# Two attentions with eight values per head: heads in 32-row quadrants, stacks made once per layer

### What does this kernel compute?

```python
# layer 0, on the modulated norm x of 2 x 512 rows; H = 16, hd = 8
qkv = (x @ Wqkv).reshape(b, t, 3, H, hd).transpose(2, 0, 3, 1, 4)
scores = jnp.einsum('bhqd,bhkd->bhqk', q, k) * hd ** (-0.5)
scores = jnp.where(causal, scores, -jnp.inf)
attn = jax.nn.softmax(scores, axis=-1)
out = jnp.einsum('bhqk,bhkd->bhqd', attn, v)
# layer 2; NH = 16, DH = 8
q = (xm @ Wq + bq).reshape(B, S, NH, DH)
k = (xm @ Wk + bk).reshape(B, S, NH, DH)
v = (xm @ Wv + bv).reshape(B, S, NH, DH)
w = jax.nn.softmax(jnp.einsum('bqhc,bkhc->bhqk', q / DH, k), axis=-1)
y = jnp.einsum('bhqk,bkhc->bqhc', w, v).reshape(B, S, H)
```

### What does the change do?

Each head gets a 32-row quadrant of its own: in a stack, rows 32j to 32j+23 hold the three eight-row parts of head j, and the last eight rows hold a row for the maximum. The stacks of all groups are stored once to DRAM and loaded once into tiles that hold all eight groups; group 0 is made directly by a projection with replicated weights. The matmuls of the maxima and scores read 24 or 25 rows of one quadrant (row tiles), two heads side by side. The loop's unit becomes two heads, unrolled; maxima are turned by accumulating bf16 matmuls onto a copy of the query stack, and one ScalarE copy writes the result. The modulation matmuls of later layers move behind the first unit of the first attention. Cut to its core:

```diff
-        k_stack = sb("k_stack", [P, 2, T], F16)
-        q_max = sb("q_max", [96, 2, T], F16)
+        q_st = sb("q_st", [P, NGRP, T], F16)
+        k_st = sb("k_st", [P, NGRP, T], F16)
         q_exp = sb("q_exp", [P, 2, T], F16)
-        k_head = sb("k_head", [P, 2, GH, T], F16)
+        split0 = sb("split0", [P, 2, T], F16)
-        neg_max = sb("neg_max", [P, 2, KT, VW])
+        neg_max = sb("neg_max", [P, 2, KT, 2 * VW], BF16)
...
+            def pe_direct(self, pe):
+                pe.wait_ge(ln_out, self.norm.count(0))
+                pe.wait_ge(rep_made, 6 * self.n + 6)
+                for i in range(2):
+                    nc.tensor.matmul(ps[:, i, :], w_rep[:, self.n, i, :, :, :].rearrange("p j q d -> p (j q d)"), xm[:, 0, :],
+                                     start=True, stop=True).then_inc(self.dir_ps.sem, 1)
...
+            def sp_store(self, sp, b):
+                for i, parts in enumerate(((q_hi, q_lo, q_hi), (k_hi, k_hi, k_lo))):
+                    sp.wait_ge(*self.hi_ready.at(2 * b + i + 1))
+                    sp.wait_ge(*self.lo_ready.at(2 * b + i + 1))
+                    for part, tile in enumerate(parts):
+                        sp.dma_start(stacked[self.layer][i, b, :, part, :, :], tile[:, b, :]).then_inc(self.stored[b].sem, 16)
...
+                dst = ps[:, (0, 1, 0, 1, 6, 0, 1, 6)[n], 0:self.seen[t]]
+                rows = slice(VW * j, VW * j + 3 * DH)
+                last = nc.tensor.matmul(dst, q_st[rows, i, t * P:(t + 1) * P], k_st[rows, i, 0:self.seen[t]],
+                                        start=True, stop=not self.causal)
...
+            def pe_turn(self, pe, u):
+                i, p = divmod(u, 2)
+                half = slice(2 * VW * p, 2 * VW * (p + 1))
+                pe.wait_ge(*self.max_taken.at(8 * u + 8))
+                if u:
+                    pe.wait_ge(*self.max_in.at(u))
+                nc.tensor.matmul(ps[half, 6, :], ident16[:, half], q_st[:, i, :], start=True, stop=False)
                 for t in range(KT):
-                    last = nc.tensor.transpose(ps[0:VW, 6, t * P:(t + 1) * P], neg_max[:, s, t, :], ident[:, :])
-                last.then_inc(max_turned, 1)
+                    last = nc.tensor.matmul(ps[half, 6, t * P:(t + 1) * P], neg_max[:, u % 2, t, :], ident_max[:, :],
+                                            start=False, stop=(t == KT - 1))
+                last.then_inc(self.max_turned.sem, 1)
...
+                for k in self.batches[e]:
+                    off = self.start[k] - self.start[self.batches[e][0]]
+                    for h in range(2):
+                        j = 2 * p + h
+                        rows = slice(VW * j, VW * j + 3 * DH + 1)
+                        dst = ps[:, 2 + 2 * (m % 2) + h, off:off + self.width[k]]
+                        last = nc.tensor.matmul(dst, k_st[rows, i, k * P:(k + 1) * P], q_exp[rows, i % 2, T - self.width[k]:T],
+                                                start=True, stop=not self.causal)
...
+            def pe_unit(self, pe, u):
...
+                maxima(0)
+                maxima(1)
+                self.pe_turn(pe, u)
+                maxima(2)
+                maxima(3)
+                values(0)
+                self.pe_scores(pe, u, 0)
+                self.pe_scores(pe, u, 1)
+                maxima(4)
+                maxima(5)
+                values(1)
+                self.pe_scores(pe, u, 2)
+                maxima(6)
+                maxima(7)
+                if self.ne == 4:
+                    self.pe_scores(pe, u, 3)
...
-            def dve_keys(dve, i, s, uses, j, reuse):
-                if j == 0:
-                    dve.wait_ge(loaded[s], uses * 32 + 64)
-                if reuse:
-                    dve.wait_ge(score_ps, i * 8 - 16 + 2 * j + 2)
-                nc.vector.tensor_scalar(k_head[:, s, j, :], k_stack[:, s, :], headmask[:, j:j + 1], None,
-                                        ALU.mult).then_inc(k_made, 1)
...
+            def act_unit(self, act, u):
+                i, p = divmod(u, 2)
+                half = slice(2 * VW * p, 2 * VW * (p + 1))
+                act.wait_ge(*self.max_turned.at(u + 1))
+                nc.scalar.copy(q_exp[half, i % 2, :], ps[half, 6, :]).then_inc(self.max_in.sem, 1)
...
+            def sp(self, sp):
+                def load(n, b, g0, g1):
+                    for i, st in enumerate((q_st, k_st)):
+                        src = stacked[self.layer][i, b, GH * g0:GH * g1].rearrange("(g j) q d t -> (j q d) g t", j=GH)
+                        sp.dma_start(st[:, NG * b + g0:NG * b + g1, :], src).then_inc(self.loaded[n].sem, 16)
+                sp.wait_ge(pad_stored, 16 * 8)
+                self.proj.sp_store(sp, 0)
+                self.proj.wait_stored(sp, 0)
+                load(0, 0, 1, 2)
+                load(1, 0, 2, NG)
+                self.proj.sp_store(sp, 1)
+                self.proj.wait_stored(sp, 1)
+                load(2, 1, 0, 1)
+                load(3, 1, 1, NG)
```

More of the change, by code:

```diff
@@ L323, in setup_dve @@
             nc.vector.tensor_copy(cols[:, 0:NFIRST], ps[:, 7, 0:NFIRST]).then_inc(cols_ready, 1)
+            parts = ident[:, :].rearrange("p (j q d) -> p q j d", j=GH, q=4)
+            nc.vector.tensor_scalar(ident_max[:, :], ident[:, :], 1.0 / MAXC, None, ALU.mult).then_inc(rep_ready, 1)
+            for i in range(2):
+                nc.vector.reduce_sum(part_col[:, i:i + 1], parts[:, 1 + i, :, :], mybir.AxisListType.XY).then_inc(rep_ready, 1)
+            nc.vector.reduce_sum(pad_col[:, 0:1], parts[:, 3, :, 0], AX_X).then_inc(rep_ready, 1)
+            nc.vector.reduce_sum(pad_col[:, 1:2], ident[:, :].rearrange("p (a d) -> p d a", d=DH)[:, 0, :], AX_X).then_inc(rep_ready, 1)
+            dve.wait_ge(rep_ready, 5)
+            dve.wait_ge(pad_made, 1)
+            dve.wait_ge(const_made, 1)
+            nc.vector.tensor_scalar(pad_rows[:, 1, :], pad_rows[:, 0, :], pad_col[:, 1:2], MAXC, ALU.add, ALU.mult).then_inc(pad_made, 1)
+            nc.vector.tensor_scalar(rep_b[:, 0, 1:2], pad_col[:, 0:1], MAXC, None, ALU.mult).then_inc(rep_ready, 1)
             for b in range(NB):
@@ L543, in dve, with __init__, at @@
                         behind(dve, b)
+        class Line:
+            def __init__(self, sem, base):
+                self.sem, self.base = sem, base
+            def at(self, n):
+                return self.sem, self.base + n
+        dir_sems = [sem("dir_ps"), sem("dir_hi"), sem("dir_ready")]
+        qk_sems = [sem("qk_ps"), sem("hi_ready"), sem("lo_ready")]
+        v_sems = [sem("v_ps"), sem("v_ready")]
+        stored_sems = [sem(f"stored{b}") for b in range(NB)]
+        loaded_sems = [sem(f"loaded{n}") for n in range(4)]
+        group_sems = [sem("v_made"), sem("pv_done"), sem("out_free")]
+        max_sems = [sem("max_ps"), sem("max_taken")]
+        turn_sems = [sem("max_turned"), sem("max_in")]
+        exp_sems = [sem("score_ps"), sem("exp_done")]
         class Projections:
@@ L549, in __init__ @@
                 self.layer, self.norm, self.w, self.bias = layer, norm, (wq, wk, wv), (bq, bk)
[L550 to L589, removed]
@@ new lines, in pe_keys, with pe_values @@
+            def pe_keys(self, pe, b, i):
+                pe.wait_ge(ln_out, self.norm.count(b))
+                nc.tensor.matmul(ps[:, self.qk_bank[b][i], :], self.w[i], xm[:, b, :], start=True, stop=True).then_inc(self.qk_ps.sem, 1)
+            def pe_values(self, pe, b):
+                for k in range(KT):
+                    last = nc.tensor.matmul(ps[:, self.v_bank[b], k * P:(k + 1) * P], xm[:, b, k * P:(k + 1) * P], self.w[2],
+                                            start=True, stop=True)
+                last.then_inc(self.v_ps.sem, 1)
@@ new lines, in act_direct, with act @@
+            def act_direct(self, act):
+                act.wait_ge(rep_ready, 6)
+                if self.n:
+                    act.wait_ge(mods_done, 6)
+                for i in range(2):
+                    act.wait_ge(*self.dir_ps.at(i + 1))
+                    nc.scalar.activation(split0[:, i, :], ps[:, i, :], ACT.Identity, scale=part_col[:, i:i + 1],
+                                         bias=rep_cb[:, self.n, i:i + 1]).then_inc(self.dir_hi.sem, 1)
+            def act(self, act, b):
+                for i, hi in enumerate((q_hi, k_hi)):
+                    act.wait_ge(*self.qk_ps.at(2 * b + i + 1))
+                    nc.scalar.activation(hi[:, b, :], ps[:, self.qk_bank[b][i], :], ACT.Identity,
+                                         bias=self.bias[i]).then_inc(self.hi_ready.sem, 1)
+                act.wait_ge(*self.v_ps.at(b + 1))
+                nc.scalar.copy(v_all[:, b, :, :, :].rearrange("p g k n -> p k g n"),
+                               ps[:, self.v_bank[b], :].rearrange("p (k g n) -> p k g n", k=KT, g=NG)).then_inc(self.v_ready.sem, 1)
@@ new lines, in dve_direct, with dve @@
+            def dve_direct(self, dve):
+                for i, st in enumerate((q_st, k_st)):
```

(227 more changed lines are left out.)

318 lines of the change are left out of this document (134 added, 184 removed).

### What does the profiler show before the change?

One profiled execution on the slowest core, in us unless ns is written; L12 is line 12 of the kernel. 1 busy time (PEld: TensorE's weight loads), 2 busy tenths in 40 slices (PEclk: granted clock), 3 DMA queues, 4 the chain that ended last, 5 costly groups with the idle time before them and its releaser, 6 DMA issues.

```text
span 633.3 us, 9225 instructions
## 1 busy us (share of the span) xinstructions
PE 576.0 (91%) x2920; PEld 226.1 (36%) x2920; DVE 372.0 (59%) x678; ACT 335.4 (53%) x463; POOL 157.2 (25%) x131
## 2 busy tenths in 40 slices
PE   5888899989998689999997969999999999999997
PEld 3544444423342222222222424333333333333333
DVE  5676676423652688878812176666676666666220
ACT  3234555645505236666682645666556666655434
POOL 9200000200000000000020204455554455555400
PEclk9879999999999869999999989999999999999999
DMA  6630000000000130000000014222222221221001
GB/s 212 183 110 27 32 19 25 2 0 1 0 0 1 44 106 20 23 29 23 19 1 12 1 50 104 72 51 71 63 76 63 64 62 50 59 63 28 0 1 33
DMA packets 31501, 28.47 MB, mean 45 GB/s; under 512 B 4820, under 2 KB 30213, under 8 KB 31477
## 3 DMA queue, kind: packets, MB, share of 16 engines
q1 hardware_dynamic: 28868, 22.86, 12.9%
q0 software_dynamic: 1120, 3.61, 1.8%
q10 hardware_dynamic: 1488, 1.70, 0.8%
HBM read 10.91 MB, written 3.67 MB: 23 GB/s over the span
## 4 chain that ended last, share of the span: by engine, by line
PE 67%; DVE 11%; DMA 8%; ACT 7%; issue 4%; SPq 3%; DVEq 0%; ACTq 0%
PE ps L1151 11%; DMA q_max<-split 7%; DVE neg_max L733 5%; PE ps L680 5%; PE ps L1115 5%; PE ps L641 5%; PE ps L667 5%; PE ps L502 3%; PE ps L1140 3%; PE ps L1141 3%; PE ps L1207 2%; PE ps L497 2%; PE ps L975 2%; PE ps L1092 2%; PE ps L960 2%
## 5 line engine op out<-in xcount | busy, mean ns | idle before, releaser
L733 DVE TENSOR_REDUCE neg_max<-ps 128x1 f32<-128x512 f32 (+3 forms) x256 | 137.0, 582 | 21.3 <-PE ps L644 13.1
L749 ACT ACTIVATE big<-ps 128x1024 f32<-128x1024 f32 (+2 forms) x128 | 107.0, 864 | 64.5 <-PE ps L670 34.0
L641 PE MATMUL ps<-k_head,q_max 96*128 96x512 f16 (+3 forms) x256 | 86.8, 375 | 20.5 <-DVE neg_max L733 9.8
L1324 POOL TENSOR_TENSOR big<-big 128x1024 f32<-128x1024 f32 x32 | 75.3, 2353 | 114.3 <-ACT big L1234 114.3
L1291 DVE TENSOR_REDUCE neg_max<-ps 128x1 f32<-128x512 f32 x128 | 84.4, 687 | 30.8 <-PE ps L1115 30.5
L1151 PE MATMUL ps<-big,w_ada 128*64 128x512 f32 x256 | 76.2, 617 | 0.6
L1234 ACT ACTIVATE big<-ps 128x1024 f32<-128x1024 f32 x64 | 63.6, 1022 | 15.7 <-PE ps L1141 15.3
L799 POOL COPY v_pad<-v_all 128x128 f32 (+1 forms) x16 | 4.6, 293 | 265.4 <-PE ps L680 191.2
L667 PE MATMUL ps<-q_exp,k_head 128*128 128x512 f16 (+3 forms) x256 | 69.8, 351 | 0.7 <-ACT big L749 0.5
L680 PE MATMUL ps<-big,v_pad 128*32 128x512 f32 (+3 forms) x512 | 56.7, 523 | 0.3 <-ACT big L749 0.3
L1225 ACT ACTIVATE q_b<-ps 32x512 f16<-32x512 f32 x32 | 18.7, 584 | 66.8 <-PE ps L1124 66.4
(11 more groups left out here) (198 smaller groups left out, 795.3 us busy)
## 6 DMA issues: line engine op xcount, KB each, us to landing
k_a<-k_hi SPq DMA_DIRECT2D x64, 64.0 KB, 2.0
q_a<-q_hi SPq DMA_DIRECT2D x32, 64.0 KB, 2.0
q_a<-q_lo SPq DMA_DIRECT2D x32, 64.0 KB, 2.0
k_b<-k_lo SPq DMA_DIRECT2D x32, 64.0 KB, 2.0
q_b<-q_hi SPq DMA_DIRECT2D x32, 64.0 KB, 2.0
w_pair<-in_L_cond_W_qkv SPq DMA_DIRECT2D x8, 192.0 KB, 2.8
q_exp<-split SPq DMA_DIRECT2D x14, 96.0 KB
k_stack<-split SPq DMA_DIRECT2D x12, 96.0 KB
```

The source lines that it names most:

```text
L641: last = nc.tensor.matmul(dst, q_max[:, s, t * P:(t + 1) * P], k_head[0:96, s, j, 0:seen[t]], start=True, stop=not causal)
L733: nc.vector.tensor_reduce(neg_max[:, s, t, DH * j:DH * j + 1], ps[:, max_bank(n, first), 0:seen[t]], AX_X, ALU.max, negate=True).then_inc( ...
L749: nc.scalar.activation(probs[:, s, j, at:at + n], src, ACT.Exp, scale=scale).then_inc(exp_done, 1)
L1324: nc.gpsimd.tensor_tensor(out=half_sum[:, h, :], in0=probs[:, 0, h, 0:2 * T], in1=probs[:, 0, h, 2 * T:4 * T], op=ALU.add).then_inc(pair3_ ...
```

### How long did it take before?

| what | value |
|---|---|
| time, median of three runs (lowest, highest) | 635.19 us (632.71, 639.44) |
| profiled execution, span from the first to the last instruction | 633.3 us |
| TensorE busy | 576.0 us, 91% |
| VectorE busy | 372.0 us, 59% |
| ScalarE busy | 335.4 us, 53% |
| VectorE maxima of both attentions (L733), 256 reductions | 137.0 us |
| VectorE key masking (L724), 64 multiplications | 21.1 us |
| ScalarE exponentials of both attentions (L749), 128 | 107.0 us |
| TensorE maxima (L641) / scores (L667) / values (L680) | 86.8 / 69.8 / 56.7 us |

### What was predicted before the run?

It took both attentions as bound by TensorE and waits taking turns with it. Gains of 17 us in the second attention and about 4.5 in the first, 21 off 635, gave 614 us, 8 in 10 between 598 and 635.

### What happened to the run time?

The kernel now needs 13.8% more time.

The changed kernel takes 725.69 us (median of four runs, 720.03 to 727.66) against 637.32 us for the kernel before (four runs too, 632.71 to 641.08): a ratio of 1.1377, with a 95% interval of 1.1328 to 1.1425. It became 88 us slower.

The account below looks back on a forecast made before the run.

Parts of the forecast that it names:

- the price of a row tile: Rounds of both attentions: row-tiled pairs overlap at full-clock times, first scores about 0.4 us, a round about 6.0 or 5.6 us.
- a rival, for an idle TensorE: Inside the rounds: idle TensorE falls to the half clock, each round takes 7.3 us, kernel 650 us; slower had chance 0.14.
- The rival's other half: Same slower case: row-tiled pairs don't overlap, each round takes 7.3 us and the kernel 650 us; slower had chance 0.14.
- The sum at the full clock: Second attention: one unit's round adds up to about 6.0 us; fifteen rounds 90 us against 91, no gain.
- the turn and the copy: Second attention's round: turn of the maxima (estimated 0.6 us) and copy (0.58 us) stand in the round's sum.
- The ends of the second attention: Start to first maximum 4.5 us instead of 10.6; first maxima 4.8 rather than 9.6; about 5 us less behind the last maximum.
- The late stacks: First attention: its stacks travel beside the weights, which takes 4 us off the gain.
- a gain of about 4.5: First attention: gains of 5, 3 and 3.5 us, less 3 for the rounds and 4 for the stacks: about 4.5 us.

### Why was the prediction wrong?

The forecast was 614 us, faster; the kernel takes 725.69 us. The main cause of the 88 us is that maxima and scores read only 24 or 25 of the 128 rows. This costs in two ways, which meet in the first attention, where 81.4 us were lost: the granted clock is 0.50 throughout its rounds, and the row-tiled products take turns with full-height mask matmuls. Ending the turns alone brings 63 us back, ending both 82. With the masks read from the same few rows as the products, and nothing else changed, the kernel took 662.25 us, although the clock stayed at 0.56 in these rounds. With full height for maxima and scores, which ends the turns and the low clock together (the scores then read the query stack itself, and the exponential has a smaller scale), it took 644.14 us at a clock of 1.00. A group of four heads of the first attention took 22.04 us as changed, 13.55 with such masks, 12.50 at full height, and 11.4 in the kernel before. Few rows bring the clock down without masks and without waits: with only 24 rows read (and the exponential's scale set to suit) the kernel before went from 1.00 to 0.50 and 0.55 in the rounds of its two attentions, and took 792.82 us.

**The step that failed: the price of a row tile.** The forecast took TensorE's times at the full clock, with two heads side by side, and saw the half clock only as a rival, for an idle TensorE, at 7.3 us a round (from one unit of two heads to the next) and 650 us in all; its own terms give 659. The half clock came without any idling: busy for 147.00 of 147.00 us at 0.50. The round of a unit took 11.0 us in the first attention (22.04 for a group of two units), not 7.3. The rival's other half, that the pairs would not overlap, came true for the maxima of the first attention, where a mask stands between two heads, and is wrong where none does. In the second attention of the changed kernel (start us, us, engine, line, tile):

```profile
387.17 0.61 PE L760 MATMUL ps<-q_exp,k_st 25*128 25x512 f16 x2
387.19 0.61 PE L725 MATMUL ps<-k_st,q_st 24*128 24x512 f16 x2
387.57 0.63 PE L760 MATMUL ps<-q_exp,k_st 25*128 25x512 f16 x2
```

Four products of 512 columns, on four quadrants, start within 0.02 us, and the next pair 0.40 us later, at the half clock (0.51 from 386 to 389 us). The Trainium skill, page "TensorE: Matmul & The Clock Gate", section "Measured speedup vs the span model", gives 3.07 times for four row tiles of 32 rows and 512 columns; the trace agrees that four run together, here with 24 and 25 rows. This is probably why no more than 11.0 us were lost between the markers around the second attention, at a clock of 0.70; no run shows it by itself.

**A cost that the forecast did not have: alternation.** In the first attention a full-height mask matmul follows each row-tiled product of the maxima. At the full clock the changed kernel shows, in its first unit:

```profile
29.93 0.39 PE L725 MATMUL ps<-k_st,q_st 24*128 24x512 f16 x1
...
30.24 0.10 PEld L728 LDWEIGHTS ps<-mask_q,ident 128*128 128x128 f16 x1 [0.23 <-issue]
30.24 0.23 PE L728 MATMUL ps<-mask_q,ident 128*128 128x128 f16 x1
30.41 0.38 PE L725 MATMUL ps<-k_st,q_st 24*128 24x512 f16 x1
```

and the kernel before, for the same widths:

```profile
113.62 0.38 PE L641 MATMUL ps<-k_head,q_max 96*128 96x512 f16 x1
113.63 0.10 PEld L644 LDWEIGHTS ps<-mask_q,ident 128*128 128x128 f16 x1
...
113.84 0.22 PE L644 MATMUL ps<-mask_q,ident 128*128 128x128 f16 x1
113.90 0.27 PE L667 MATMUL ps<-q_exp,k_head 128*128 128x256 f16 x1
```

Product and mask take 0.48 us instead of 0.28, from the start of the product to the start of the next. Before, the mask's weights are loaded while the product runs (113.63, 0.01 us behind its start); after, the load starts 0.31 us behind the product's start (30.24). The Trainium skill, page "TensorE: Matmul & The Clock Gate", section "The mechanism", says that a weight load goes ahead of running matmuls where it meets another row group or the background weight buffer; these rows show a case where it does not, a full-height load behind a row tile. By these rows the 128 masks of the maxima would cost 26 us more at the full clock (an estimate). The mask also stands between two heads that could run together. At the half clock of the first attention product and mask take 0.75 us (107.28 to 108.03). With the masks read from the same quadrant, the first attention lost 18.1 us against the kernel before instead of 81.4 (first marker at 171.8 us). So the loss there is clock and alternation together. How it splits stays open, since no run has the alternation at the full clock all through.

**The sum at the full clock: in the second attention it was about right.** The granted clock was full in some rounds of the changed kernel's second attention. Here is one of them, in the window and in the chain that ended last (start us, us, what):

```profile
353.77:359.62 5.85, 4.93 (x37) 1.27 (x37) 4.97 (x9) 4.05 (x6) 0.30 (x1) 1.00 0.00 0
```

```profile
353.77 1.29 DVE neg_max L880 x2
...
355.49 0.99 PE ps L776 x8
356.49 0.34 PE ps L760 x2
...
356.85 1.95 ACT big L910 x2
...
358.85 0.39 PE ps L760 x2
359.23 0.33 PE ps L725 x2
...
359.62 1.29 DVE neg_max L880 x2
```

From one pair of reductions to the next 5.85 us pass (5.89 in another round at 1.00, from 391.19 to 397.08 us), where 6.0 were forecast. Its terms are others than the forecast's, so part of the agreement is luck: the turn and the copy (1.2 us in the forecast) run beside the reductions from 353.91 to 355.15 us, and two exponentials stand on the chain (1.95 us), not one. Fifteen such rounds would take 88 us (an estimate) against 91 in the kernel before. The ends of the second attention came out near the forecast too, as the run with full height put back shows. There the first maximum comes 5.2 us behind the start of the projections (215.79 to 221.00) rather than 10.6; 4.5 were forecast. From the end of the last reduction to the last values copy 10.6 us pass (331.56 to 342.16) rather than 15.0 (320.12 to 335.12): 4.4 less, about 5 forecast. The late stacks, 4 us in the forecast, show no cost, for no DMA wait is on the chain.

With full height put back the kernel still came out at 1.0083 of the kernel before, no gain, but full height also ends the running side by side. A round of the second attention then takes 7.11 us, 5.73 of them TensorE's queue in order; with the scores' pairs kept (full height for the maxima alone) it takes 6.68. In the first attention a round took 6.25 us at full height (half of 12.50) where 5.6 were forecast, and the first marker came 9.2 us later than before (162.9 and 153.7) where a gain of about 4.5 was forecast. No run has the row-tiled pairs at the full clock throughout, so what the change would be worth there stays open.

### What carries over to other kernels?

Before cutting matmuls to a few rows to run them side by side, price them at the half clock: a matmul stream can be busy all the time and still be granted the lower level, and every other matmul in that stage then pays too. Don't mix row tiles with full-height matmuls one by one; where a mask has to be added, read it from the same rows. Here that alone took the changed kernel from 725.69 to 662.25 us. Before judging a structure by a run that puts something back, see what else goes with it: full height put back the clock, but took the pairs away, and a round went to 7.11 us where a stretch of the changed kernel at the full clock shows 5.85.

### What did the runs show of the hardware?

- The granted clock fell with the number of rows that the matmuls read, with TensorE busy: 0.50 at 152.00 of 152.00 us busy with 24 rows for maxima and scores, 1.00 at 63.68 of 70.00 us with 96 and 128 rows, both in the rounds of the first attention of one structure; 0.55 and 1.00 in the second. Why few rows lead to the lower level was not found out.
- The rows read went with the clock, not the rows that hold something other than zero, as far as two different kernels can show it. In the kernel before, the head mask leaves 24 of the 96 key rows of a maxima product other than zero, and its rounds had 1.00; the changed kernel reads 24 such rows and no others for it, and had 0.50 in the first attention.
- Full-height matmuls for the maxima alone were enough for a clock of 1.00 in the second attention's rounds, although the scores went on with 25 rows.
- A weight load of full height behind a row tile of 512 columns started 0.31 us behind the start of that tile's matmul, where it started 0.01 us behind that of a 96-row product: 0.48 us for product and mask instead of 0.28 at the full clock.
